# An identity matrix made by VectorE, ten DMA adds instead of thirteen, and a new placement of all work in a two-layer convolution block

## What was changed

The identity is no longer made by GpSimd (`memset` and `affine_select`). VectorE makes it: a running sum along the free axis gives 1 to 32 in each row, a transpose of 32x32 blocks turns it, and an equality of the two on the four diagonal blocks gives the ones. The jobs whose result is added by a DMA are ten instead of thirteen (groups 6, 10 and 12 are added by VectorE), the chains are twelve instead of thirteen, and the sequence of jobs, of stores and all places are new.

```diff
-ORDER = "00010011000101001110100010111111"
+ORDER = "00010110000011010110100010111111"
-CHAIN_SIZES = (1, 2, 2, 3, 3, 3, 3, 4, 3, 3, 2, 2, 1)
+CHAIN_SIZES = (1, 2, 2, 3, 3, 3, 2, 5, 3, 3, 2, 3)
-ADD_BY_DMA = (0, 1, 2, 3, 4, 5, 6, 7, 8, 9, 10, 11, 12)
+ADD_BY_DMA = (0, 1, 2, 3, 4, 5, 7, 8, 9, 11)
...
-S_PLACES = (-0.9, -0.75, 0.05, 3.05, 4.05, 5.05, 6.1, 8.05, 8.1, 9.1, 10.05, 12.05, 13.1, 15.05, 18.05, 19.1,
-    21.05, 23.05, 24.1, 26.05, 28.05, 30.05, 32.05, 33.05, 40.05, 42.05, 43.05, 47.05, 48.05, 49.05, 51.05, 57.05)
+S_PLACES = (-0.9, -0.75, 0.05, 2.05, 3.05, 5.05, 7.05, 8.05, 9.1, 11.05, 12.05, 13.1, 15.05, 17.05, 20.05, 22.05,
+    23.05, 24.1, 25.05, 27.05, 28.05, 29.1, 34.05, 36.05, 40.05, 41.05, 42.05, 47.05, 48.05, 50.05, 52.05, 53.05)
...
-ADD_PLACES = {0: 8.05, 1: 15.05, 2: 21.05, 3: 27.05, 4: 31.05, 5: 46.05, 6: 38.05, 7: 46.1, 8: 43.05, 9: 52.05,
-    10: 56.05, 11: 56.1, 12: 58.05}
-STORE_ORDER = (0, 1, 2, 3, 4, 6, 8, 5, 7, 9, 10, 11, 13, 12, 14)
+ADD_PLACES = {0: 8.05, 1: 21.05, 2: 14.05, 3: 27.05, 4: 29.05, 5: 34.05, 7: 40.05, 8: 44.05, 9: 53.05, 11: 57.05}
+STORE_ORDER = (0, 2, 1, 3, 4, 5, 6, 7, 8, 9, 10, 12, 13, 11, 14)
...
@@ spread, on GpSimd
-                if (p, a) == (0, 0):
-                    pool.wait_ge(ident_ready, 2)
@@ GpSimd, ahead of its loop
-            nc.gpsimd.memset(ident[:], 0.0).then_inc(ident_ready, 1)
-            pool.wait_ge(ident_ready, 1)
-            nc.gpsimd.affine_select(out=ident[:], in_=ident[:], compare_op=ALU.not_equal, fill=1.0, base=0,
-                                    pattern=[[-1, C]], channel_multiplier=1).then_inc(ident_ready, 1)
@@ turn_weights, on TensorE
-                    pe.wait_ge(ident_ready, 2)
+                    pe.wait_ge(ident_ready, IDENT_STEPS)
@@ VectorE, after its four constants
+            def make_identity():
+                nc.vector.memset(ident[:], 0.0).then_inc(ident_ready, 1)
+                dve.wait_ge(consts_ready, 4)
+                nc.vector.tensor_tensor_scan(along[:], warm[:, 0:QUADRANT].bitcast(F32),
+                                             warm[:, 0:QUADRANT].bitcast(F32), 0.0, ALU.mult, ALU.add).then_inc(ident_ready, 1)
+                dve.wait_ge(ident_ready, 2)
+                nc.vector.transpose(across[:], along[:]).then_inc(ident_ready, 1)
+                dve.wait_ge(ident_ready, 3)
+                for j in range(C // QUADRANT):
+                    at = slice(QUADRANT * j, QUADRANT * (j + 1))
+                    nc.vector.tensor_scalar(ident[at, at], along[at], across[at, 0:1], None,
+                                            ALU.is_equal).then_inc(ident_ready, 1)
```

More of the change, by code:

```diff
@@ L29 @@
 LAYERS = 2
-ORDER = "00010011000101001110100010111111"
-CHAIN_SIZES = (1, 2, 2, 3, 3, 3, 3, 4, 3, 3, 2, 2, 1)
-ADD_BY_DMA = (0, 1, 2, 3, 4, 5, 6, 7, 8, 9, 10, 11, 12)
+ORDER = "00010110000011010110100010111111"
+CHAIN_SIZES = (1, 2, 2, 3, 3, 3, 2, 5, 3, 3, 2, 3)
+ADD_BY_DMA = (0, 1, 2, 3, 4, 5, 7, 8, 9, 11)
 SQUARE0_ON_DVE = (0, 1)
-ROWS_PLACES = (-0.95, 0.1, 0.2, 2.2, 2.3, 2.4, 2.6, 4.1, 4.2, 4.35, 7.05, 7.2, 7.35, 8.05, 10.15, 10.3, 10.5,
-    13.05, 13.2, 13.4, 16.05, 16.25, 16.4, 18.05, 23.05, 23.15, 23.2, 24.05, 26.05, 26.15, 27.05, 29.05)
@@ L51 @@
-STAT_PLACES = (-0.85, 1.05, 6.05, 9.05, 13.05, 19.05, 24.05, 30.1, 36.05, 44.05, 49.1, 55.05, 58.05)
+ROWS_PLACES = (-0.95, 0.1, 0.2, 2.05, 2.15, 2.45, 4.05, 4.15, 4.3, 5.1, 7.05, 7.2, 8.05, 10.1, 10.4, 13.05, 13.15,
+    13.3, 13.4, 14.1, 14.2, 20.05, 20.15, 20.3, 23.05, 23.15, 23.2, 26.05, 26.15, 26.35, 28.05, 28.15)
+SQUARE_PLACES = (None, None, 0.15, 2.1, 0.3, 2.3, 4.1, 2.2, 2.35, 4.35, 4.2, 7.1, 7.25, 10.05, 10.25, 10.3, 10.15,
+    13.1, 13.2, 13.35, 14.05, 14.15, 15.1, 20.1, 20.2, 20.25, 20.35, 23.1, 23.35, 26.1, 26.25, 28.1)
@@ new lines @@
+MEAN_SQUARE_PLACES = (-0.9, 0.25, 2.25, 4.25, 7.15, 10.2, 13.25, 15.05, 20.4, 23.25, 26.2, 28.2)
+ROOT_PLACES = (-0.85, 1.05, 2.4, 5.05, 7.3, 10.35, 13.45, 15.15, 20.45, 23.3, 26.3, 28.25)
+W_ACT_PLACES = {("weights", 0): 0.05, ("weights", 1): 0.35}
+S_PLACES = (-0.9, -0.75, 0.05, 2.05, 3.05, 5.05, 7.05, 8.05, 9.1, 11.05, 12.05, 13.1, 15.05, 17.05, 20.05, 22.05,
+    23.05, 24.1, 25.05, 27.05, 28.05, 29.1, 34.05, 36.05, 40.05, 41.05, 42.05, 47.05, 48.05, 50.05, 52.05, 53.05)
+STAT_PLACES = (-0.85, 1.05, 4.05, 9.05, 13.05, 18.05, 24.05, 29.05, 37.05, 43.05, 49.05, 54.05)
@@ L86 @@
 UNITS = 2
+IDENT_STEPS = 3 + C // QUADRANT
 STEPS = ("variance", "guarded variance", "inverse", "bias of s", "mean W 1", "second inverse", "correction", "std",
@@ L206, in build @@
         ident = sb("ident", [C, C])
+        along = sb("along", [C, QUADRANT])
+        across = sb("across", [C, QUADRANT])
         z_ps = ctx.enter_context(nc.psum_tensor("z_ps", [C, Z_RING, Z_BANKS, 512], F32))
@@ L595, in _ @@
             nc.vector.memset(summing[:], 1.0 / QUADRANT).then_inc(consts_ready, 1)
+            make_identity()
             other_work(-1)
```

## What the kernel has to compute

```python
def _gn(v, G=32, eps=1e-5):                 # v is (B=4, 128, 192, 192); groups lie along its last axis
    B_, H_, W_, C_ = v.shape
    g = v.reshape(B_, H_, W_, G, C_ // G)
    m = jnp.mean(g, axis=(1, 2, 4), keepdims=True)
    s = jnp.var(g, axis=(1, 2, 4), keepdims=True)
    return ((g - m) / jnp.sqrt(s + eps)).reshape(v.shape)

# one layer: K = 7 taps, O = 128; the grid made from the offsets is not used
kern = jnp.einsum('bchw,fc->bfhw', x, kernel_w) + kernel_b[None, :, None, None]
kern = kern.reshape(B, O, K, H, W)
out = jnp.einsum('bchw,bokhw->bohw', x, kern)

x = x + _L0_conv_ref(_gn(x), ..., L0_conv_kernel_w, L0_conv_kernel_b)
x = x + _L1_conv_ref(_gn(x), ..., L1_conv_kernel_w, L1_conv_kernel_b)
```

## Baseline

| | before |
|---|---|
| median of 3 runs | 137.21 us (137.18 to 137.91) |
| profiled execution | 138.11 us; span of its slowest core 136.0 us, of the others 133.1 to 135.6 |
| VectorE (DVE) busy | 96.1 us, 71% |
| TensorE (PE) busy | 106.4 us, 78% |
| GpSimd (POOL) busy | 70.4 us, 52% |
| ScalarE (ACT) busy | 74.6 us, 55% |
| DMA | 27.60 MB; queue of loads and stores 41.5%, queue of the adds 29.8% of 16 engines' span |

### Its profile

The page is one execution under the profiler, slowest core; times in us unless marked ns, Lnnn a source line. Parts: engine busy times, 40 slices in busy tenths (PEclk is TensorE's granted clock), DMA queues, the critical chain, the costliest instruction groups (busy, mean ns, idle before and its releaser), DMA issues.

```text
span 136.0 us, 2162 instructions; the slowest of 8 cores (133.1 to 136.0 us)
## 1 busy us (share of the span) xinstructions
PE 106.4 (78%) x584; PEld 64.9 (48%) x584; DVE 96.1 (71%) x243; ACT 74.6 (55%) x198; POOL 70.4 (52%) x149
## 2 busy tenths in 40 slices
PE   5930069943999799999999999999999999975000
PEld 4710066721446254666556565675474567642000
DVE  1064001146877499989999999999999999899600
ACT  3040004503848999989999898937357863520000
POOL 5000000051900769669449793998796995893000
PEclk9998556998559999999999999999999999999955
DMA  3999999999400026464762539836799998999993
GB/s 92 225 281 277 338 328 328 317 351 329 182 5 2 2 58 115 173 116 116 209 152 108 107 71 203 322 65 122 235 184 203 323 339 160 276 211 255 403 386 147
DMA packets 6987, 27.60 MB, mean 203 GB/s; under 512 B 832, under 2 KB 832, under 8 KB 6976
## 3 DMA queue, kind: packets, MB, share of 16 engines
q1 hardware_dynamic: 5040, 19.79, 41.5%
q0 software_dynamic: 1936, 7.68, 29.8%
HBM read 10.36 MB, written 9.44 MB: 146 GB/s over the span
## 4 chain that ended last, share of the span: by engine, by line
PE 47%; issue 24%; DVE 14%; POOL 7%; ACT 1%; DVEq 0%; POOLq 0%
PE z_ps L462 32%; PE rows_ps L446 9%; POOL s_wide L384 7%; DVE z_ps L569 5%; PE z_ps L469 4%; DVE y_sb L569 3%; DVE x_sb L577 2%; PE stat_ps L435 1%; ACT s_rows L352 1%; DVE beta L550 1%; DVE inv_var L522 0%; ACT s_rows L324 0%; DVE stat_ps L542 0%; DVE s_bias L525 0%; DVE warm L592 0%
## 5 line engine op out<-in xcount | busy, mean ns | idle before, releaser
L462 PE MATMUL z_ps<-x_sb,wt 128*128 128x288 f32 x256 | 74.3, 430 | 3.8 <-DVE x_sb L577 3.6
L384 POOL PARTITION_BROADCAST s_wide<-s_rows x128 | 60.1, 596 | 31.5 <-ACT s_rows L352 18.2
L462 PEld LDWEIGHTS z_ps<-x_sb,wt 128*128 128x128 f32 x256 | 46.3, 194 | 29.4 <-DVE x_sb L577 10.4
L569 DVE SCALAR_TENSOR_TENSOR z_ps<-z_ps,beta,s_wide 128x576 f32<-128x576 f32 x38 | 31.1, 819 | 6.4 <-POOL s_wide L384 5.0
L332 ACT ACTIVATE act_junk<-x_sb 128x1152 bf16<-128x1152 f32 x30 | 34.6, 1155 | 1.3 <-DVE x_sb L577 1.3
L577 DVE TENSOR_TENSOR x_sb<-z_ps,x_sb 128x576 f32<-128x576 f32 x38 | 28.7, 756 | 0.6
L446 PE MATMUL rows_ps<-x_sb,summing 128*32 128x288 f32 x256 | 23.7, 443 | 2.8 <-ACT wt L316 2.1
L352 ACT ACTIVATE s_rows<-s_rows,s_bias,inv_var 128x288 f32<-128x288 f32 x32 | 18.5, 619 | 8.5 <-DVE s_bias L525 8.5
L324 ACT ACTIVATE s_rows<-rows_ps 128x288 f32<-128x288 f32 x32 | 12.9, 403 | 15.2 <-PE rows_ps L446 15.0
L569 DVE SCALAR_TENSOR_TENSOR y_sb<-z_ps,beta,s_wide 128x576 f32<-128x576 f32 x26 | 20.5, 810 | 0.6 <-issue 0.3
L390 POOL DMA_DIRECT2D x_sb<-y_sb x13 | 11.8, 933 | 5.7 <-DVE y_sb L569 5.6
(11 more groups left out here) (35 smaller groups left out, 47.4 us busy)
## 6 DMA issues: line engine op xcount, KB each, us to landing
x_sb<-x SPq DMA_DIRECT2D x16, 576.0 KB, 17.4
out<-x_sb SPq DMA_DIRECT2D x15, 576.0 KB, 4.8
x_sb<-y_sb POOLq DMA_DIRECT2D x13, 576.0 KB, 5.8
w_in<-w SPq DMA_DIRECT2D x2, 448.0 KB, 9.6
out<-x_sb SPq DMA_DIRECT2D x2, 288.0 KB, 5.2
b_in<-b POOLq DMA_DIRECT2D x2, 3.5 KB, 7.8
```

Of the source, the lines that this page charges most:

```text
L384: nc.gpsimd.partition_broadcast(s_wide[:, p % S_RING, ROW * j:ROW * (j + 1)], s_rows[row, p % ROW_RING], channels=C).then_inc(s_spread, 1)
L462: mm = nc.tensor.matmul(z_of(p, a)[:, k], wt[:, layer], unit_of(x_sb[:, g], a)[:, k], start=True, stop=True)
L569: nc.vector.scalar_tensor_tensor(out=to, in0=z, scalar=beta[:, column:column + 1], in1=unit_of(s_wide[:, p % S_RING], a), op0=ALU.add, op1 ...
```

## A guess before measuring

The prediction took the start and VectorE to bound the kernel; -6.0 (start) + 3.0 (VectorE's work) - 0.5 (tail) - 2.2 (idle) = -5.7 us gave 131.5 us, range 128.0 to 135.5 us.

## Timing with the edit

Faster: a run takes 15.2% less time than it did.

| | before | after |
|---|---|---|
| median | 137.56 us (137.18 to 138.37, 4 runs) | 116.73 us (116.35 to 116.97, 4 runs) |
| ratio | | 0.848, 95% interval 0.843 to 0.853 |
| span of the slowest core | 136.0 us | 114.8 us |
| mean granted TensorE clock, all cores | 0.905 to 0.920 | 0.982 to 0.996 |
| VectorE busy | 96.1 us (71%) | 100.1 us (87%) |

The change takes 20.8 us off. Where some executions of a kernel ran longer at a lower granted clock, its time is the median of the others. The kernel after is faster with 4.0 us more work on VectorE, so what went is waiting. Three stretches of the slowest core's trace show where: up to VectorE's first multiply, from there to the end of its last add, and the tail in which only stores are left.

What follows compares the result with a forecast made beforehand.

Steps and rivals of the forecast that it cites:

- takes one of the two code waits away: GpSimd's start: only affine_select's wait goes; the broadcast's stays, 10.0 to 14.9 us from 10.4 us; first multiply 6 us earlier.
- the theory: GpSimd's start, formed for the experiments: switching code to affine_select and back to the broadcast costs 14.9 and 10.0 us.
- The early turned weights: Start: the turned weights, waiting for the identity until 18 us, come earlier too, so nothing else holds the first product.
- VectorE's own work: VectorE: six more adds, 4.5 us, less one chain, 1.5 us: net +3.0 us; identity under 1 us while waiting for x.
- The tail: Stores after VectorE's last add: three fewer DMA adds lighten the crowded last 40 us, perhaps 0.5 of 7.8 us.
- The idle time after the first multiply: VectorE after its first multiply: new places take 2 to 3 us of 8 us idle, 2.2 us in the sum.

## Afterwards

### Why the prediction missed

The prediction was 131.5 us with a range of 128.0 to 135.5 us; the time is 116.73 us. The direction was right, and the size was off by more than a factor of three: 5.7 us forecast, 20.8 us measured.

**The step that failed: "takes one of the two code waits away".** The prediction took the two long waits of GpSimd before the change, 14.9 us before affine_select and 10.0 us before the first broadcast, for two first uses, each with its own fixed price. So it kept the broadcast's wait, let it begin at 10.4 us and put the first multiply at 23 us. The multiply came at 14.23 us, because both waits went: the second, too, stood only in the kernels in which affine_select ran ahead of every broadcast (10.0, 10.4 and 10.4 us). The main cause of the measured outcome is that affine_select no longer runs there and both waits are gone, and it is worth 16.2 us, where the whole change brought 20.8 us: with VectorE's identity alone, all places as before, the kernel took 121.61 us against 137.76 us. Put back into the kernel after, GpSimd's identity cost 16.4 us (133.16 us). And with affine_select kept, but one small broadcast in front of it, the kernel before took the same 121.61 us, affine_select ran at 3.38 us and no wait on GpSimd longer than 0.25 us stood behind nothing that the profile names. That the waits hang on the order of GpSimd's first operations is shown. That code arrives in them was the prediction's reading, and the theory's; no run shows what passes in them.

That the second wait might stand there only because of affine_select was not weighed, and the range left no room for it. Nor did a broadcast's wait have to begin when its row was ready, at 10.4 us: in the kernel after, the first broadcast started at 9.97 us, right behind its row, and the small broadcast, asked for near 2.6 us, started at 2.77 us.

**The early turned weights do not count by themselves.** The prediction named them beside the wait. With VectorE's identity and an affine_select that nobody reads, the first product came at 11.31 us, and a single execution took 137.54 us, as before.

**VectorE's own work was sized well.** Forecast +3.0 us, measured +2.7 us (six more adds of 0.756 us, less a chain); from the first multiply on it worked 90.9 us before and 93.6 us after. The identity took 1.6 us (1.56 to 3.15 us), not under 1 us, in time in which it waited for x.

**The tail was mis-sized: "perhaps 0.5 us", measured 5.3 us.** The price of an add was read rightly, 3.1 us of all DMA engines; the consequence was not drawn. Three of them are 9.3 us, in a kernel whose DMA engines were 97% busy or more from 98 to 127 us, and Sync stores in a fixed order, each store behind its group's add. With VectorE's identity in all four kernels, thirteen adds leave a tail of 8.2 us at the old places and 8.0 us at the new, ten leave 2.5 us at both. Which of the three adds matters for it stays open.

**The idle time after the first multiply fell by 3.7 us, forecast 2.2 us**, from about 8.2 to 4.5 us. Some 1.2 to 1.3 us of it went with the waits: with VectorE's identity alone the idle time fell from 8.2 to 6.9 us, and with GpSimd's identity put back into the kernel after it rose from 4.5 to 5.7 us. The places have part in it only together with ten adds: the kernel with VectorE's identity and ten adds took 119.78 us at the old places and 116.73 us at the new, 3.0 us less, while with thirteen adds the new places gained nothing (121.61 us at the old, 122.60 us at the new).

The sum from the traces: -14.8 (start) + 2.7 (work) - 5.3 (tail) - 3.7 (idle) = -21.1 us, of a span that fell by 21.2 us. The forecast sum was -5.7 us; of the 15.4 us between the two, 8.8 us are the start, 4.8 us the tail, 1.5 us the idle time and 0.3 us the work.

### What to carry to other kernels

When a GpSimd instruction stands for many microseconds behind nothing that the profile names, ask which of GpSimd's operations come first, and in what order: here one odd operation, ahead of every broadcast, came with a wait before it and a wait behind it, of 14.9 and 10.0 us. Its price is read by removing it or by putting the operation that the kernel lives on in front of it; here either took both waits away. Two waits of one kind in a row need not be two independent prices, as these were not; ask for each whether it would exist without the other. And where the DMA engines are full near the end (here 97% busy or more), ask what is taken off them as time of the tail: here three adds fewer, of 3.1 us each, took 5.5 to 5.7 us off it.

### What the runs showed of the hardware

- A GpSimd broadcast asked for at 2.6 us after launch started at 2.77 us, with 0.17 us of wait. Why it had no longer wait there was not tried.
- affine_select ran either 14.9 us after its memset or 0.16 us after it, on the same operands; the only difference was the small broadcast ahead of it. On all 8 cores of the kernel with the small broadcast the wait was 0.16 us.
- In the three kernels with affine_select ahead of every broadcast the first wait took 14.9, 14.7 and 13.8 us on the slowest core (12.7 to 15.4 us over all cores), the second 10.0, 10.4 and 10.4 us (8.8 to 10.9 us), while the loads of x filled the DMA engines (98% to 101% busy from 8 to 32 us in the kernel before). Whether those loads lengthen the waits was not tried.
- TensorE's granted clock before was at full speed up to 10 us. TensorE ran nothing from 8.8 to 18.1 us, and the mean granted clock was 0.50, half speed, from 13.6 to 20 us and 1.00 from 24 us. It was 0.50 again from 34 to 37 us, after TensorE had stood idle for 2.0 and 2.1 us, and 1.00 from 41 us. After the change it stayed at full speed up to the last two slices; the means over the span are 0.911 and 0.982 on the slowest cores.
